# A recurrent cell between two FFNs: state products gathered in one bank, transposes of x moved behind the last scores, earlier q low part and earlier scratch writes

**Profiler page.** How to read it: one execution, slowest core, us unless ns; L and a number is a source line. 1 busy time by engine, 2 the same in 40 slices (tenths; PEclk the granted TensorE clock), 3 DMA queues, 4 the chain that set the end, 5 groups by cost and what they waited for, 6 DMA issues and landing times. The chain is left out here.

```text
span 2140.3 us, 37023 instructions
## 1 busy us (share of the span) xinstructions
PE 2069.8 (97%) x12096; PEld 1748.6 (82%) x12096; DVE 1611.2 (75%) x3159; ACT 1211.1 (57%) x2379; POOL 577.9 (27%) x657
## 2 busy tenths in 40 slices
PE   6999999997999999999999999999996999999998
PEld 4888888886888888888888888888875788888886
DVE  7777777775878787877778787878776777777775
ACT  5877778784443434343434434343432777778776
POOL 3221222211233332324232333323241221222211
PEclk9999999999999999999999999999996999999999
DMA  4211222124565564646565655556463111122111
GB/s 157 94 59 59 78 78 78 53 103 135 149 172 161 148 171 138 186 129 180 141 176 155 165 156 153 168 142 181 130 183 106 59 60 59 78 78 78 59 39 59
DMA packets 102157, 254.59 MB, mean 119 GB/s; under 512 B 10368, under 2 KB 19088, under 8 KB 90080
## 3 DMA queue, kind: packets, MB, share of 16 engines
q1 hardware_dynamic: 96608, 244.16, 37.9%
q10 hardware_dynamic: 5328, 9.52, 1.4%
q0 software_dynamic: 176, 0.34, 0.0%
HBM read 169.83 MB, written 84.15 MB: 119 GB/s over the span
## 5 line engine op out<-in xcount | busy, mean ns | idle before, releaser
L396 DVE TENSOR_TENSOR ffn_h_lo<-ffn_hb,ffn_h_hi 128x512 fp32r<-128x512 f32 x512 | 353.2, 690 | 149.9 <-ACT ffn_h_hi L316 143.7
L312 ACT ACTIVATE ffn_hb<-ffn_hb,w_b 128x512 f32<-128x512 f32 x512 | 338.8, 662 | 84.5 <-PE ffn_hb L431 69.3
L316 ACT ACTIVATE ffn_h_hi<-ffn_hb 128x512 fp32r<-128x512 f32 x512 | 307.3, 600 | 16.3
L818 ACT ACTIVATE cell_wt<-cell_wt,cell_cols 128x128 f32<-128x128 f32 x512 | 160.1, 395 | 124.7 <-DVE cell_wt L980 124.7
L728 POOL TENSOR_TENSOR cell_state_bd<-cell_state,w_head_mask 128x260 f32<-128x260 f32 x128 | 100.5, 805 | 280.0 <-DVE cell_state L1014 276.4
L1149 PE MATMUL cell_wb<-vo_hi,cell_xt_hi 128*128 128x512 f32 x384 | 158.8, 413 | 6.4 <-ACT cell_og L798 6.2
L1151 PE MATMUL cell_wb<-vo_lo,cell_xt_hi 128*128 128x512 f32 x384 | 151.0, 393 | 0.0
L1150 PE MATMUL cell_wb<-vo_hi,cell_xt_lo 128*128 128x512 f32 x384 | 150.1, 391 | 0.0
L276 POOL TENSOR_TENSOR ffn_xb<-x_first,w_b_half 128x512 f32<-128x512 f32 x64 | 86.7, 1384 | 232.3 <-DVE out_buffer L363 224.6
L276 POOL TENSOR_TENSOR ffn_xb<-ffn_x_odd,w_b_half 128x512 f32<-128x512 f32 x64 | 87.3, 1396 | 225.0 <-DVE out_buffer L363 225.0
L1230 PEld LDWEIGHTS cell_n_b<-cell_v,cell_a 128*128 128x128 f32 x1024 | 137.8, 196 | 8.9 <-DVE cell_a L987 0.8
(11 more groups left out here) (193 smaller groups left out, 5902.1 us busy)
## 6 DMA issues: line engine op xcount, KB each, us to landing
cell_d_wide<-cell_d_scratch SPq DMA_DIRECT2D x32, 1024.0 KB, 5.9
cell_k_stack<-cell_k_scratch SPq DMA_DIRECT2D x96, 256.0 KB, 4.0
cell_q_stack<-cell_q_scratch SPq DMA_DIRECT2D x96, 256.0 KB, 6.2
x_after_ffn<-out_buffer SPq DMA_DIRECT2D x16, 1024.0 KB, 3.9
x_first<-x_after_ffn SPq DMA_DIRECT2D x32, 512.0 KB, 7.3
out_buffer<-x_after_ffn SPq DMA_DIRECT2D x32, 512.0 KB, 4.1
cell_k_scratch<-cell_k_parts SPq DMA_DIRECT2D x32, 512.0 KB, 6.7
cell_q_scratch<-cell_q_parts SPq DMA_DIRECT2D x32, 512.0 KB, 3.5
```

Source lines behind the costliest of these rows:

```text
L312: nc.scalar.activation(bank[:, :], bank[:, :], ACT.Gelu_apprx_tanh, bias=b1[:, j:j + 1]).then_inc(gelu_done, 1)
L316: nc.scalar.activation(h_hi[:, j % RING], bank[:, :], ACT.Copy).then_inc(h_hi_done, 1)
L396: nc.vector.tensor_tensor(h_lo[:, j % RING], h_bank[j % RING][:, :], as_f32(h_hi[:, j % RING]), ALU.subtract)\
L818: last = nc.scalar.activation(wt[:, g, j, c], wt[:, g, j, c], ACT.Exp, bias=cols[:, n.parity, c, r:r + 1])
```

**Old kernel.**

| | before |
|---|---|
| median of 3 runs | 2144.05 us (2142.93 to 2144.43) |
| profiled execution | 2142.15 us, span 2140.3 us |
| busy over the span: TensorE, VectorE, ScalarE, GpSimd | 97%, 75%, 57%, 27% |
| busy from 1000 to 1200 us (cell): TensorE, VectorE, ScalarE, GpSimd | 199.02, 157.56, 84.99, 65.91 us |
| granted TensorE clock from 1000 to 1200 us | 1.00 |
| one step of the cell (same instruction in two steps, 1033.41 and 1068.11 us) | 34.7 us |
| TensorE's only visible wait, 700 to 1500 us: v projection for the tanh of the output gate | 4.5 us in 23 times |
| ScalarE's wait before the high part of turned x, 1000 to 1137.6 us (4 steps) | 12.4 us |
| VectorE's wait for scores before an attend, the same stretch | 5.3 us, of it 1.32 us in one place of each step |
| from DMA issue to landing, q parts and k parts to scratch; spread of the decay sums | 3.5 and 6.7 us; 5.9 us |

**Task.**

```python
def ffn(x):                       # half of it is added, before and behind the cell
    P = einsum('bsd,dr->bsr', x, U1)             # 512 -> 128
    H = gelu(einsum('bsr,rf->bsf', P, V1) + b1)  # 128 -> 2048
    Q = einsum('bsf,fr->bsr', H, U2)
    return einsum('bsr,rd->bsd', Q, V2) + b2

def cell_step(C, n, m, q_t, k_t, v_t, i_t, f_t):  # 8 heads, k 32 wide, v 64 wide
    m_new = maximum(f_t + m, i_t)
    f_act, i_act = exp(f_t + m - m_new), exp(i_t - m_new)
    C = f_act * C + i_act * outer(k_t, v_t)
    n = f_act * n + i_act * k_t
    h_t = (q_t * scale) @ C / (maximum(abs((q_t * scale) @ n), exp(-m_new)) + 1e-6)
    ...

x = x + 0.5 * ffn(layernorm(x))
x = x + (sigmoid(og) * (norm(h) * ln_w + ln_b)) @ Wout.T   # q, k, v, og, i, f: projections of layernorm(x)
x = x + 0.5 * ffn(layernorm(x))
```

**Patch.** The state products of both chunks of a step are made together, behind the numerator of chunk 1 of the step before, into the gate bank gb; one ScalarE copy takes them to SBUF, and VectorE's state updates read that copy. The second update stands behind the first gated h. On TensorE the transposes of x for n+2 go behind scores 1,1 and ahead of v of chunk 1; on VectorE the normalisation of x goes behind the first division, and q's low part ahead of the second attend. GpSimd's spreading of the state waits for the numerator or for both gated h. The sync engine writes q and k parts to scratch ahead of the decay sums, and reads the stacks when the last scores are done.

```diff
@@ -579,7 +579,7 @@
         e_d = sb("e_d", [P, 2, G, TOK])
-        state = sb("state", [P, G, DV1])
+        state, new_part = sb("state", [P, G, DV1]), sb("new_part", [P, 2, G, DV1])
         state_bd = sb("state_bd", [P, G, HG, DV1])
@@ -593,12 +593,12 @@
         og_bank = (wb[1], s_b)
-        new_part = slice(HG * DV1, HG * DV1 + DV1)
+        new_bank = gb[:, 0:2 * G * DV1].rearrange("p (c g e) -> p c g e", c=2, g=G)
...
             q_mm q_done q_hi_done q_lo_done k_mm k_done k_hi_done k_lo_done v_mm v_done og_mm og_tanh_done og_done ogw_done kt_mm k_w_done q_d_done
-            e_done wt_done s_done a_done n_done den_step h_done c_done keep_c_done keep_c_turned bd_done
+            e_done wt_done s_done a_done n_done new_done new_copied den_step h_done c_done keep_c_done keep_c_turned bd_done
             h_stats_raw h_stats_done h_veps_done h_rstd_done h_scaled_done ho_done
@@ -651,9 +651,11 @@
-            def restack(n):
+            def write_both(n):
+                write_parts(n, "q_lo_done", q_parts, q_scratch, "q_written")
                 write_parts(n, "k_lo_done", k_parts, k_scratch, "k_written")
-                write_parts(n, "q_lo_done", q_parts, q_scratch, "q_written")
+
+            def read_both(n):
                 read_stack(n, (0, 1, 0), k_stack, k_scratch, "k_written", "k_stacked")
@@ -669,9 +671,10 @@
                 if res:
+                    write_both(n + 1)
                     spread_d(n + 1)
-                if res:
-                    restack(n + 1)
+                    sp.wait_ge(S["s_done"], n.count(4, 4))
+                    read_both(n + 1)
                 if ln:
@@ -685,7 +688,8 @@
             spread_d(At(0, 0))
-            restack(At(0, 0))
+            write_both(At(0, 0))
+            read_both(At(0, 0))
             with sp.Fori(0, NS // 2 - 2) as pair:
@@ -721,6 +725,10 @@
             def spread(n, c):
+                if c == 0:
+                    pool.wait_ge(S["n_done"], n.count(2, c + 1))
+                else:
+                    pool.wait_ge(S["ho_done"], n.count(2, 2))
                 if c == 1 and n.parity == 1:
@@ -817,6 +825,11 @@
                 last.then_inc(S["wt_done"], 1)
+
+            def new_evac(n):
+                act.wait_ge(S["new_done"], n.count(1, 1))
+                act.wait_ge(S["c_done"], n.count(4))
+                nc.scalar.activation(new_part[:, :, :, :], new_bank, ACT.Copy).then_inc(S["new_copied"], 1)
@@ -839,6 +852,7 @@
                 e_d_evac(n)
+                new_evac(n)
                 gate_tanh(n + 1)
@@ -871,7 +885,9 @@
                 hot_evac(n, 0)
-                if not ahead:
+                if ahead:
+                    new_evac(n + 1)
+                else:
                     for i in NEXT_PARTS[8:]:
@@ -1009,10 +1025,15 @@
+                if c == 0:
+                    dve.wait_ge(S["new_copied"], n.count(1, 1))
+                    dve.wait_ge(S["bd_done"], n.count(4))
+                else:
+                    dve.wait_ge(S["bd_done"], n.count(4, 2))
                 for g in range(G):
...
                     nc.vector.scalar_tensor_tensor(state[:, g], state[:, g], e_d[:, n.parity, g, last:last + 1],
-                                                   n_b[:, g, new_part], ALU.mult, ALU.add).then_inc(S["c_done"], 1)
+                                                   new_part[:, c, g], ALU.mult, ALU.add).then_inc(S["c_done"], 1)
@@ -1089,6 +1110,8 @@
                     following.statistics(nc, dve)
+                if ahead:
+                    q_low(n + 1)
                 attend(n, 0, 1)
@@ -1100,6 +1123,8 @@
                 normalise(n, 0)
+                if ln_ahead:
+                    x_norm(n + 2)
                 if ahead:
@@ -1108,11 +1133,9 @@
                 h_moments()
-                if ahead:
-                    q_low(n + 1)
-                if ln_ahead:
-                    x_norm(n + 2)
                 gated(n, 0)
+                update_state(n, 1)
+                keep_state(n)
                 if not n.offset:
@@ -1122,11 +1145,11 @@
                 h_statistics(n, 1)
-                update_state(n, 1)
+                if ahead:
+                    hot_evac(n, 0)
+                else:
+                    staging.low(dve, NEXT_PARTS[8])
                 h_moments()
-                if ahead:
-                    hot_evac(n, 0)
-                keep_state(n)
                 gated(n, 1)
@@ -1135,7 +1158,7 @@
                 else:
-                    for i in NEXT_PARTS[8:]:
+                    for i in NEXT_PARTS[9:]:
                         staging.low(dve, i)
@@ -1163,6 +1186,7 @@
                 pe.wait_ge(S["cols_done"], n.count(1))
+                pe.wait_ge(S["new_copied"], n.count(1))
                 cols_of = [slice(k * GATES, (k + 1) * GATES) for k in range(KD)]
@@ -1227,17 +1251,21 @@
                     for j in range(HG):
-                        nc.tensor.matmul(n_b[:, g, j * DV1:(j + 1) * DV1], a[:, g, j * C:(j + 1) * C],
-                                         v1[:, n.parity, c, g * HG + j], start=False, stop=(j == HG - 1))
-
-            def state_product(n, c):
-                for g in range(G):
-                    for j in range(HG):
-                        r = g * HG + j
-                        last = nc.tensor.matmul(n_b[j * DK:(j + 1) * DK, g, new_part],
-                                                k_w[:, n.parity, c, r * DK:(r + 1) * DK], v1[:, n.parity, c, r],
-                                                start=True, stop=True)
+                        last = nc.tensor.matmul(n_b[:, g, j * DV1:(j + 1) * DV1], a[:, g, j * C:(j + 1) * C],
+                                                v1[:, n.parity, c, g * HG + j], start=False, stop=(j == HG - 1))
                 last.then_inc(S["n_done"], 1)
+
+            def state_products(n):
+                pe.wait_ge(S["k_w_done"], n.count(2, 2))
+                pe.wait_ge(S["v_done"], n.count(2, 2))
+                for c in range(2):
+                    for g in range(G):
+                        for j in range(HG):
+                            r = g * HG + j
+                            last = nc.tensor.matmul(new_bank[j * DK:(j + 1) * DK, c, g],
+                                                    k_w[:, n.parity, c, r * DK:(r + 1) * DK], v1[:, n.parity, c, r],
+                                                    start=True, stop=True)
+                last.then_inc(S["new_done"], 1)
@@ -1265,9 +1293,8 @@
                 turn(n + 1)
+                state_products(n)
                 gates(n + 1)
-                pe.wait_ge(S["k_w_done"], 2)
-                pe.wait_ge(S["v_done"], 2)
@@ -1286,7 +1313,6 @@
                 numerator(n, 0)
-                state_product(n, 0)
                 scores(n, 1, 0)
@@ -1294,26 +1320,23 @@
                 scores(n, 1, 1)
+                if ln_ahead:
+                    turn(n + 2)
                 if ahead:
...
                 numerator(n, 1)
-                state_product(n, 1)
-                if ahead:
-                    pe.wait_ge(S["k_w_done"], f.count(2, 2))
+                if ahead:
+                    state_products(f)
                 else:
...
                 turn_h(n, 0)
-                if ln_ahead:
-                    turn(n + 2)
                 if ahead:
...
                 out_proj(n, 0)
-                if ahead:
-                    pe.wait_ge(S["v_done"], f.count(2, 2))
-                else:
+                if not ahead:
                     pe.wait_ge(S["y_done"], n.count(2))
```

More of the change, by code:

```diff
@@ L1124, in step @@
                 h_statistics(n, 1)
-                update_state(n, 1)
-                h_moments()
                 if ahead:
                     hot_evac(n, 0)
-                keep_state(n)
+                else:
+                    staging.low(dve, NEXT_PARTS[8])
+                h_moments()
                 gated(n, 1)
```

**After the run.** The kernel now needs 0.54% less time.

The changed kernel takes 2131.97 us (median of 5, 2130.5 to 2134.07) beside 2143.44 us for the kernel before (5 runs): ratio 0.9946, 95% interval 0.9932 to 0.996.

The account below looks back on a forecast made before the run. TensorE, 99% busy in the recurrent cell, was taken as the limit: 0.34 us won, less a 0.2 to 0.3 us wait and up to 0.1 us, left 0 to 3 us over 31 steps. Forecast 2141 us, likely 2133 to 2147.

Parts of the forecast that it names:

- adds no matmul and removes none: TensorE, whole step: the change was said to leave the number of matmuls as it was; no time was put on this.
- their 0.37 us: TensorE, first eight state products ahead of the scores (1063.08 to 1063.45): taken out, so TensorE is ready 0.37 us earlier.
- a change between kinds of matmul: TensorE, at the moved transposes of x: one more switch between kinds of matmul, estimated to cost up to 0.1 us.
- the tanh wait: TensorE, behind the last scores: v's projection waits for ScalarE's tanh of the output gate, 0.34 us a step, then covered.
- the new wait for x: TensorE, ahead of the moved transposes: waits for VectorE's normalised x, 0.2 to 0.3 us a step.
- only give slack: Second half of the step: the state products' copy and q's low part fall in ScalarE and VectorE waits; no TensorE gain.
- The rival: Early q and k writes queue ahead of decay sums; ScalarE delays turned h 0.3 us a step: 2153 us; slower, chance 0.14.

**Why the prediction was wrong.**

**The main cause: the narrow state products no longer stand in the middle of the step.** TensorE changed twice a step from 128-column weights to 32-column weights and back, once behind each numerator. The change makes the 16 products in one group, so one such excursion a step is gone. Without it, first numerator and following scores take 3.055 us instead of 3.562 us with 8 products between, 0.507 us less; the same 8 products added to the common group cost 0.225 us there (0.366 to 0.591). Net 0.28 us of the 0.33 us that a step got shorter. With this regrouping alone the kernel took 2136.95 us against 2143.83, and its step 34.452 us against 34.671. With the same products split again into two groups, all else of the change kept, it took 2141.99 us: the gain was gone. With the products doubled inside one group, 8 products cost 0.227 us, so the rest of the 0.507, 0.28 us, is what the way in and out costs: the border.

**What the border is.** In the kernel before, the first 32-column matmul starts 0.205 us behind the start of the numerator's last one, and the scores start 0.150 us behind the start of the last product; with no group between, the scores start 0.083 us behind the numerator. With 128-column weights in the same place, written to all 128 partitions, the border is gone: the 1.79 us that the group then adds are its 16 matmuls at the 0.112 us that stand between matmuls of the numerator. The weight loads show the same. The first load of a 32-column group starts together with its matmul, and so does the first load behind the group, while in the same places wide weights are loaded 0.06 us ahead and the scores' behind them 0.03 us. My reading is that TensorE runs empty at both edges. The Trainium skill, in TensorEngine Tiling (Array Packing), Key Properties, says that a change of the tiling mode drains TensorE. The runs agree, with 0.28 us for the way in and out; the drain itself is read from the loads and the starts and not measured by itself, and no run parts the width of the weights from the partitions written.

**The step that failed: "adds no matmul and removes none".** The prediction took that to mean that moving eight state products is neutral, and gave their 0.37 us a role only in how early TensorE comes to the scores. The duration of a group was taken as its price. But the numerator in front of it took 2.700 us with the group behind and 2.576 without, and 0.14 us of each group's 0.366 were there whatever it held. The prediction did put up to 0.1 us on a change between kinds of matmul, but only on the one that the transposes add, and nothing on the one that the regrouping takes away. That term was missing from the sum, and it is the largest: 0.28 us a step, about 8.7 us over 31 steps. It could have been read before: the starts at both edges of the group stand 0.205 and 0.150 us behind the matmul in front, where the numerator's own are 0.112 us apart, though the engine shows as busy.

**What held: the tanh wait and the new wait for x cancel.** The prediction said that covering the tanh wins 0.34 us, and that waiting for normalised x takes 0.2 to 0.3 us of it back. Scores without any wait behind them take 0.480 us, so the tanh cost 0.353 us before (0.833) and the wait for x costs 0.329 us after (0.809). The transposes moved alone are worth 0.126 us a step: 2131.97 us against 2135.19 with the transposes put back. The forecast was 0 to 0.1. The regrouping had lengthened the tanh wait, since TensorE came to it earlier: the scores with the wait behind them went from 0.833 to 0.880 us. So the exchange of waits gains 0.07 us (0.881 to 0.809). What the forecast lacked is not in the waits: the first turned h takes 0.412 us to the next start when the transposes of x do not follow it, 0.493 when they do. The transposes themselves take 0.058 us more in their new place (0.792 to 0.850), within the 0.1 us that was estimated for one more change.

**Where the rest of the new wait's price sits.** With x normalised ahead of the first division the wait in front of the transposes vanished (0.809 to 0.480 us), and the time stayed, 2131.53 us. VectorE's orders from the third attend to the low part of turned h take 12.5 us with pauses of 0.50 us at most, and the move does not shorten them. TensorE waits for them in one place or in the other. But part of these 12.5 us is not VectorE's own work. With x normalised earlier, the second addition of a constant to the denominator (an instruction on 128x8 elements) took 0.7 us or more longer than the first in every step, and in every second step the masking of the state took 0.69 us longer than in the kernel before, both while GpSimd worked on the output gate. TensorE lost 0.36 us a step in the new place (output gate and projection together). So, as an estimate from these numbers, the overlap with GpSimd is large enough to have made this wait; no run has taken it away.

The prediction said that the copy of the state products and q's earlier low part "only give slack". That held: the kernel with these, all new orders on VectorE and the early scratch writes, and the transposes put back, has a step of 34.467 us, beside 34.452 with the products regrouped alone.

**The rival did not come.** The prediction's way to be slower was that the early q and k writes would make the decay factors late, for 2153 us. ScalarE took the exponentials of the decay at 1067.26 us right behind the copy of v, with no wait, and the kernel with the early writes and the transposes put back took 2135.19 us.

The range, 2133 to 2147 us, was built round 0 to 3 us of gain. The missing 8.7 us alone would have left about 2135 us, inside the range; with the 0.126 us a step that the transposes gave, 3.9 us over 31 steps, the time came out below it. That it lies only 1 us outside is luck: the largest term of the gain was not in the sum.

**What to carry to other kernels.**

Where TensorE is 99% busy, count the changes between shapes of weights, not only matmuls: put all narrow products of a step in one group, and price a group by the starts of its neighbours with and without it, not by its own row. In this kernel a group of 32-column products cost 0.28 us beside the products themselves, for the way in and out. And before a wait is moved away, look at what fills the engine that ends it: here 12.5 us of VectorE's orders, some of them stretched under GpSimd, moved the wait and kept its size.

**What the runs showed of the hardware.**

Besides the border above, VectorE became slower at the same work: 1611.2 to 1652.7 us. Three kinds of instruction show it. The product of q with its decay had a median of 1.01 us before and 1.73 us after; the masking of the state at the end of a sequence took 0.31 us before and 0.99 us after; the second addition of a small constant to the denominator, on only 128x8 elements, took 0.36 us before and 0.76 after (mean of 28 steps), where the first of a step took 0.17 in both. In the changed kernel they overlap GpSimd's products for the output gate. VectorE and GpSimd in the changed kernel:

```profile
...
1067.87 1.38 POOL L724 TENSOR_TENSOR cell_ogw<-cell_og,w_ln_w 128x512 f32<-128x512 f32 x1 [1.00 <-DVE cell_ho L1062]
...
1068.34 0.99 DVE L1044 TENSOR_SCALAR cell_state<-cell_state,cell_keep_c 128x130 f32<-128x130 f32 x1
...
1069.21 1.27 POOL L725 TENSOR_TENSOR cell_ogb<-cell_og,w_ln_b 128x512 f32<-128x512 f32 x1
...
1077.73 1.28 POOL L725 TENSOR_TENSOR cell_ogb<-cell_og,w_ln_b 128x512 f32<-128x512 f32 x1
...
```

And both in the kernel before, where GpSimd worked on a single column beside the masking:

```profile
...
1077.55 0.55 POOL L736 TENSOR_TENSOR cell_h_rstd<-cell_h_veps,minus_half 128x1 f32<-128x1 f32 x1
...
1077.87 0.31 DVE L1023 TENSOR_SCALAR cell_state<-cell_state,cell_keep_c 128x130 f32<-128x130 f32 x1
...
```

The Trainium skill, in SBUF — State Buffer, Who interferes with whom, has VectorE and GpSimd share a pair of ports as an exclusive lock. The trace agrees in part. The masking starts at 1068.34, inside GpSimd's 1067.87 to 1069.25, and ends at 1069.33, 0.08 us behind it; the addition to the denominator starts at 1069.78, inside 1069.21 to 1070.48, and ends at 1070.51, 0.03 us behind. Both ends stand closer behind GpSimd's than the instruction takes alone (0.31 and 0.17 us), so the trace does not show that all of their work had to wait. The product of q starts at 1077.80 in the changed kernel, just behind the start of GpSimd's 1077.73 to 1079.01, and ends at 1079.56; in the kernel before it met the end of the same GpSimd product (1082.02 to 1083.30; the product of q 1082.83 to 1083.85). It ends 0.55 us behind GpSimd's in both, so its 1.01 us before were not undisturbed either.

What this costs a kernel is measured in one place only. With the products regrouped alone the product of q and the masking are as fast as before (0.99 and 0.30 us), with the transposes put back they are slow (1.61 and 1.00 us), and the steps are 34.452 and 34.467 us: the slow ones stood where TensorE did not wait for them. In the changed kernel, and with x normalised earlier, the cost is open.
